# A two-layer network on one core: ScalarE copies the flattened attention sums, VectorE takes the positive part of a state-space scan, the qkv loads change queue, and the strided scores are shifted in two instructions

## The chip, the cores and the metric

The kernel runs on one core of a Trainium2 chip. The metric is the device time of one execution in microseconds (us), as a median of several.

## The reference, cut to what matters

```python
x = x + 0.5 * butterfly_ffn(layernorm(x))                 # x: (2, 2048, 256)
x = x + mamba(layernorm(x))
x = x + 0.5 * butterfly_ffn(layernorm(x))
x = x + 0.5 * moe(layernorm(x))
x = x + attention(layernorm(x))
x = x + 0.5 * moe(layernorm(x))

# mamba, 512 channels, 16 states
dt = softplus(dt @ dt_proj_w.T + dt_proj_b)               # rank 64 -> 512
h_t = exp(dt_t * A) * h_{t-1} + dt_t * u_t * B_t          # the scan
y = ((h * C).sum(states) + u * D) * silu(gate)

# attention, 16 heads of 16; mask: causal and (distance <= 128 or column % 64 == 0)
q, k, v = split(layernorm(x) @ w_qkv.T)
out = softmax(mask(q @ k.T / 4)) @ v @ w_out.T
```

## The kernel before

The stages follow each other with a barrier between them: the feed-forward blocks, the state-space block (mamba), routing and experts, the qkv block, attention, experts again, and a last combination. In the mamba block every engine walks the same list of 512 beats (8 blocks of 512 tokens, 64 beats each, one state of 128 channels to a beat): ScalarE makes the decay of a beat in one of three PSUM buffers, GpSimd the input of two beats, VectorE scans, TensorE turns and sums; other work is put at fixed beats (SLOT). The softplus is built from the absolute value and the positive part, which ScalarE both reads from PSUM, and an exponential and a logarithm. The qkv block takes 8 blocks of 512 tokens: VectorE combines the experts' rows, normalises and splits into high and low parts, TensorE projects, and SyncE alone issues all loads and stores, in one queue; q is stored as high, low, high. Attention takes 32 tiles of 128 queries, each in 4 groups of 4 heads: TensorE's scores, VectorE's row maxima and shifts, ScalarE's exponentials, then TensorE's transposes and products with v; scores against every 64th key are done for all heads at once. The sums with v are turned back into the PSUM buffer T_ps[1], which VectorE reads to normalise and which the next transposes of the probabilities write again.

Of the kernel before, what the change touches and what calls it, by code (L numbers as in the profile page):

```python
# [19 lines left out]
P = 128  # L20
# [726 lines left out]
def mamba_block(nc, g, a, x_in, proj_T, bc_T, x_out):  # L747
# [4 lines left out]
    with ExitStack() as ctx:  # L752
# [55 lines left out]
                    mean=29, pow=36, scale=36, turn=37, xdT=39, dt_proj=(40, 42, 44, 46), soften=(41, 43, 45, 47),  # L808
                    soft_exp=48, soft_log=49, make_dt=(60, 76, 92, 108), make_CB=68,
                    take_yT=(87, 103, 119, 135), y_turn=(88, 104, 120, 136), skip=(90, 106, 122, 138),  # L810
                    finish=(91, 107, 123, 139), out=(141, 175), take_out=(146, 180))
# [137 lines left out]
        def _(act):  # L949
# [19 lines left out]
            def soften(n, k):  # L969
                act.wait_ge(s["B_full"], B_FILL["dt_proj", n, k] + 1)  # L970
                wait(act, "dt_ready", IB * (n - 1) + k + 1)
                wait(act, "dtu_ready", IB * (n - 2) + k + 1)
                nc.scalar.activation(soft[:, k, :], B_ps[:], ACT.Abs, bias=b_dt[:, k:k + 1], scale=1.0)\
                    .then_inc(s["softened"], 1)
                nc.scalar.activation(dt[n % 2][:, k, :], B_ps[:], ACT.Relu, bias=b_dt[:, k:k + 1], scale=1.0)\
                    .then_inc(s["B_taken"], 1)
# [64 lines left out]
        def _(dve):  # L1041
# [65 lines left out]

            def take_out(n, pair):
                dve.wait_ge(s["x_loaded"], 16 * (n + 1))
                dve.wait_ge(s["B_full"], B_FILL["out", n, pair] + 1)  # L1110
                nc.vector.tensor_tensor(xr[:, 2 * pair:2 * pair + 2, :], B_ps[:].rearrange("p (j d) -> p j d", j=2),
                                        xr[:, 2 * pair:2 * pair + 2, :], ALU.add).then_inc(s["B_taken"], 1)
# [6 lines left out]
            for t in TIMES:  # L1119
                if 0 <= t < ALL:  # L1120
                    scan(t)
                for k in range(IB):
                    n = due(t, SLOT["skip"][k])
                    if n is not None:
                        add_skip(n, k)
                    n = due(t, SLOT["finish"][k])
                    if n is not None:
                        finish(n, k)
                for pair in range(2):
                    n = due(t, SLOT["take_out"][pair])  # L1130
                    if n is not None:
                        take_out(n, pair)
                for task, name in ((copy_xd, "copy_xd"), (square, "square"), (sums, "sums"), (mean, "mean"),
                                   (scale, "scale"), (make_CB, "make_CB")):
                    n = due(t, SLOT[name])
                    if n is not None:
                        task(n)
# [676 lines left out]
GH = 4  # L1814
# [8 lines left out]
def qkv_block(nc, g, a, qkv, x_in, done_dram, x_out, q_parts, k_parts):  # L1823
# [5 lines left out]
    with ExitStack() as ctx:  # L1829
# [24 lines left out]
        @block.sync  # L1854
        def _(sp):
            def load(i):
                if i >= NB:
                    sp.wait_ge(x_stored[i % NB], 16 * (i // NB))
                    sp.wait_ge(s["ln"], LN_OPS * (i - NB + 1))
                sp.dma_start(x[i % NB][:], tiles(x_in, i)).then_inc(x_loaded[i % NB], 16)  # L1860
                for j in range(TOPK):
                    sp.dma_start(got[i % NB][:, j], tiles(done_dram, j * NBLK + i)).then_inc(fetched[i % NB], 16)

            load(0)
            for name, t in w.items():
                sp.dma_start(t[:], a[name].rearrange("(k p) n -> p k n", p=P)).then_inc(w_in, 16)
            load(1)
            for b in range(BATCH):
                for c in range(2 * D // P):
                    sp.dma_start(k_parts[c * P:(c + 1) * P, b * SPAD:b * SPAD + P],  # L1870
                                 g["zeros"][:, 0:P]).then_inc(pad_stored, 16)

            def store(i, b):

                for n, dram, pad, order in ((0, q_parts, 0, (high[i % 2], low[i % 2], high[i % 2])),
                                            (1, k_parts, (b + 1) * P, (high[i % 2], low[i % 2]))):
                    sp.wait_ge(qk_low, 2 * KD * i + (n + 1) * KD)
                    rows = dram.rearrange("(f h s d) t -> f s h d t", f=KD, s=len(order), d=HD)
                    for f in range(KD):
                        for j, part in enumerate(order):  # L1880
                            sp.dma_start(rows[f, j][:, :, bass.ds(i * BLK + pad, BLK)], part[:, n * KD + f, :].bitcast(F32))\
                                .then_inc(stored[n][i % 2], 16)

            def store_x(i):
                sp.wait_ge(combined, 16 * (i + 1))
                sp.dma_start(tiles(x_out, i), x[i % NB][:]).then_inc(x_stored[i % NB], 16)

            store_x(0)
            for i in range(NBLK):
                if i + 2 < NBLK:  # L1890
                    load(i + 2)
                if i < LAST:
                    store_x(i + 1)
                store(i, i // BPB)
            for b in range(NB):
                sp.wait_ge(x_stored[b], 16 * len(range(b, NBLK, NB)))
            sp.wait_ge(pad_stored, 16 * BATCH * 2 * D // P)
            for n in range(2):
                for p in range(2):
                    sp.wait_ge(stored[n][p], 16 * NBLK // 2 * KD * (3 - n))  # L1900
# [12 lines left out]
        def _(dve):  # L1913
            def lows(i):
                for m in range(2 * KD):
                    dve.wait_ge(qk_taken, 2 * KD * i + m + 1)
                    if i >= 2:
                        dve.wait_ge(stored[m // KD][i % 2], 16 * KD * (3 - m // KD) * (i // 2))
                    low_part(nc.vector, low[i % 2][:, m, :], qk_ps[m][:], high[i % 2][:, m, :]).then_inc(qk_low, 1)
# [35 lines left out]
        def _(act):  # L1955
# [3 lines left out]
            def take_qk(i, b):  # L1959

                for m in range(2 * KD):
# [6 lines left out]
                    if i >= 2:  # L1968
                        act.wait_ge(stored[m // KD][i % 2], 16 * KD * (3 - m // KD) * (i // 2))
                    nc.scalar.copy(high[i % 2][:, m, :], qk_ps[m][:]).then_inc(qk_taken, 1)  # L1970

            act.wait_ge(w_in, 16 * 3)
# [3 lines left out]
            for i in range(LAST):  # L1976
                take_qk(i, i // BPB)
                take_xT(i + 1)
# [34 lines left out]
def attend_block(nc, g, a, qkv, q_parts, k_parts, x_in, x_out):  # L2013
# [9 lines left out]
    with ExitStack() as ctx:  # L2023
# [26 lines left out]
        OU = r.sb("OU", [P, NGR, P])  # L2050
        on = r.sb("on", [P, D])
# [8 lines left out]
                 "PT1_taken PV_done O_ready O_taken O_flat rdens on_ready O_turned OT_taken out_ready o_ready xr_in "  # L2060
# [6 lines left out]
        QK_IN = 16 * 8  # L2067
# [25 lines left out]
        def _(sp):  # L2093
# [6 lines left out]
            def load_qk(t, p, b):  # L2100
                wait(sp, "S_ready", NGR * (t - 1))
                for o in range(2):
                    for half in range(2):
# [4 lines left out]
                        q3 = q_parts.rearrange("(j o r) t -> o r j t", o=2, r=3 * HD)[o]  # L2108
                        sp.dma_start(qz[p][rows, :, o, :].bitcast(F32), q3[half * HD:half * HD + 2 * HD, :, bass.ds(t * P, P)])\
                            .then_inc(qk_in[p], 16)  # L2110
# [37 lines left out]
        def _(dve):  # L2148
# [31 lines left out]
            def shift_strided(t):  # L2180
                wait(dve, "str_exp", t)
                dve.wait_ge(s["shifts"], (t + 1) * NGR)
                nc.vector.scalar_tensor_tensor(
                    out=str_in[:].rearrange("p (h k) -> p h k", h=HEADS),
                    in0=Ss_ps[:].rearrange("p (h k) -> p h k", h=HEADS), scalar=0.25,
                    in1=shift[:].unsqueeze(2).to_broadcast([P, HEADS, NSTR]),
                    op0=ALU.mult, op1=ALU.add).then_inc(s["str_shifted"], 1)
# [12 lines left out]
            def normalise(t):  # L2200
                dve.wait_ge(s["O_flat"], t + 1)
                wait(dve, "on_ready", t)
                sums = T_ps[1][:].rearrange("p (h w) -> p h w", w=STRIP)
                nc.vector.reciprocal(rden[:], sums[:, :, HD]).then_inc(s["rdens"], 1)
                dve.wait_ge(s["rdens"], t + 1)
                wait(dve, "O_turned", t)
                nc.vector.tensor_tensor(on[:].rearrange("p (h d) -> p h d", h=HEADS), sums[:, :, 0:HD],
# [16 lines left out]
            def tile(t, p, b):  # L2224
                for gr in range(NGR):
                    if gr < NGR - 1:
                        maxima(t, gr + 1)
                    elif not is_last(t):
                        strided_tops(t + 1)
                        maxima(t + 1, 0)  # L2230
                    if gr == 2:
                        shift_strided(t)
# [24 lines left out]
        def _(act):  # L2257
# [14 lines left out]
            def exp_strided(t):  # L2272
                act.wait_ge(s["str_shifted"], t + 1)
# [13 lines left out]

            def take_OT(t):
# [4 lines left out]
            def tile(t, p, b):  # L2293
                for gr in range(NGR):
                    if gr == 1 and not is_first(t):
                        take_PTs(t - 1)
                    if gr == 0 and not is_first(t, 2):
                        take_OT(t - 2)
                    if gr < NGR - 1:
# [17 lines left out]
            take_PTs(LAST)  # L2317
            take_OT(LAST)

        @block.tensor  # L2320
        def _(pe):
            def scores_strided(t, p, b):
                pe.wait_ge(s["q_ready"], t + 1)
                wait(pe, "str_shifted", t)
# [23 lines left out]
            def turn_P(t, gr, c):  # L2348
# [5 lines left out]
                else:  # L2354
# [3 lines left out]
                    if gr == 2:  # L2358
                        wait(pe, "on_ready", t)
# [44 lines left out]
            def turn_O(t, taken):  # L2404
                pe.wait_ge(s["on_ready"], t + 1)
                pe.wait_ge(s["PT1_taken"], taken)
# [68 lines left out]
def attention(nc, g, a, x_in, done_dram, x_mid, x_out):  # L2475

    with ExitStack() as ctx:
# [3 lines left out]
        q_parts = nc.dram_tensor("q_parts", (3 * D, TOK), F32).ap()  # L2481
# [115 lines left out]
```

## Time and profile before

| what | value |
|---|---|
| time, median of 3 | 3292.52 us (3291.15 to 3293.94) |
| the profiled execution's own time | 3293.37 us |
| its span | 3291.6 us, mean granted clock of TensorE 0.908 |
| PE, DVE, ACT, POOL busy in the span | 81%, 58%, 52%, 42% |
| mamba block: the dA exponentials run | from 486.9 to 1281.5 us |
| qkv block: high parts of q and k are made | from 2035.4 to 2156.9 us |
| attention: the windows' exponentials run | from 2196.3 to 2730.6 us |
| DVE's 384 scans that start from a kept state, in mamba | 466.1 us busy, 63.1 us idle before them, 42.6 of it for ACT's dA |
| ACT's copies of a 128x512 PSUM tile to SBUF in attention (L2280) | 600 ns each |

A busy share over the whole span is an average over stages in which different engines set the pace, so each part of the change is read from its own stage. PE is TensorE, DVE VectorE, ACT ScalarE, POOL GpSimd and SP SyncE; L2183 is line 2183 of the kernel before. An idle time in front of an instruction is put down to what released it last.

### The profile page before, as it was taken

What the parts mean: (1) busy time and instruction counts of PE and PEld (TensorE: products, weight loads), DVE (VectorE), ACT (ScalarE), POOL (GpSimd) and SP (SyncE); (2) the same over time, 40 slices, a digit from 0 to 9 for tenths busy, and PEclk for the clock granted to TensorE, in tenths of its full rate; (3) what the DMA queues carried; (4) which work ended last, traced back from release to release, by engine and by line L of the source; (5) the groups of instructions that cost most, each with busy time, mean ns of one, the idle gap of its engine ahead of it and who ended that gap; (6) DMA issues with size and microseconds to landing.
All of it is one profiled execution on the core that took longest, in us unless ns stands there. A gap on an engine that the chain in (4) does not pass through costs nothing. (4 is left out here: it accounts for less than half of the span.)

```text
span 3291.6 us, 54380 instructions
## 1 busy us (share of the span) xinstructions
PE 2659.4 (81%) x20561; PEld 2182.1 (66%) x20624; DVE 1921.7 (58%) x3154; ACT 1724.4 (52%) x3178; POOL 1366.4 (42%) x744
## 2 busy tenths in 40 slices
PE   1797957888888886998499996748888887399993
PEld 1687825665666665797389995536666666389992
DVE  7653218888888897654533334636666665533334
ACT  1542428888998896542154542226555562254540
POOL 6110019889888895111267761000000001276750
PEclk7898978999999999997599998779999996599996
DMA  6112742233323331115323224765555556223316
GB/s 247 65 46 64 212 93 58 64 91 79 74 58 68 78 79 59 39 33 193 101 86 102 86 62 133 259 165 112 110 113 113 108 99 206 83 81 105 100 49 212
DMA packets 280768, 344.02 MB, mean 105 GB/s; under 512 B 29939, under 2 KB 222325, under 8 KB 277844
## 3 DMA queue, kind: packets, MB, share of 16 engines
q1 hardware_dynamic: 262484, 297.59, 33.8%
q0 software_dynamic: 12288, 31.60, 3.0%
q10 hardware_dynamic: 5760, 11.57, 0.9%
q8 instruction: 162, 2.65, 0.3%
q14 instruction: 74, 0.61, 0.1%
HBM read 234.37 MB, written 108.02 MB: 104 GB/s over the span
## 5 line engine op out<-in xcount | busy, mean ns | idle before, releaser
L933 POOL TENSOR_TENSOR mam_dBu<-mam_Bq,mam_dtu 128x1024 f32<-128x1024 f32 x256 | 603.0, 2387 | 36.2 <-DVE mam_h L1094 20.5
L1094 DVE TENSOR_TENSOR_SCAN mam_h<-mam_dA_ps,mam_h_last,mam_dBu 128x512 f32<-128x512 f32 x384 | 466.1, 1266 | 63.1 <-ACT mam_dA_ps L993 42.6
L1191 PE MATMUL mam_hT_ps<-g_ident,mam_h 128*128 128x128 f32 x2048 | 330.7, 297 | 73.2 <-ACT mam_hT L1006 70.2
L1191 PEld LDWEIGHTS mam_hT_ps<-g_ident,mam_h 128*128 128x128 f32 x2048 | 272.4, 196 | 163.0 <-ACT mam_hT L1006 116.9
L993 ACT ACTIVATE mam_dA_ps<-mam_dt,g_neg_A 128x512 f32<-128x512 f32 x512 | 364.8, 713 | 19.1 <-DVE mam_h L1094 17.8
L1713 ACT ACTIVATE expert_hid_high<-expert_h_ps,expert_b 128x512 fp32r<-128x512 f32 x256 | 176.1, 688 | 352.0 <-PE expert_h_ps L98 325.4
L1006 ACT COPY mam_hT<-mam_hT_ps 128x512 f32<-128x512 f32 x512 | 307.5, 601 | 62.5 <-PE mam_hT_ps L1191 62.0
L102 DVE TENSOR_TENSOR expert_hid_low<-expert_h_ps,expert_hid_high 128x512 fp32r<-128x512 f32 x256 | 177.1, 692 | 231.8 <-ACT expert_h_ps L1713 231.8
L1339 POOL TENSOR_TENSOR route_rstd<-route_mv,g_minus_half 128x4 f32<-128x4 f32 x16 | 19.4, 1214 | 678.0 <-DVE route_mv L1355 678.0
L2269 ACT ACTIVATE att_probs<-att_S_ps,att_shift 128x256 f32<-128x256 f32 x512 | 200.6, 475 | 190.9 <-DVE att_shift L2177 187.4
L96 PE MATMUL expert_y_ps<-expert_w_high,expert_hid_high 128*128 128x256 f32 x1024 | 285.9, 279 | 0.0
L97 PE MATMUL expert_y_ps<-expert_w_high,expert_hid_low 128*128 128x256 f32 x1024 | 283.5, 277 | 0.0
L98 PE MATMUL expert_y_ps<-expert_w_low,expert_hid_high 128*128 128x256 f32 x1024 | 283.3, 277 | 0.0
L1632 POOL DMA_INDIRECT done<-expert_y,g_send x128 | 127.5, 996 | 217.5 <-DVE expert_y L1746 203.2
L96 PE MATMUL expert_h_ps<-expert_xT_high,expert_w_high 128*128 128x512 f32 x512 | 201.9, 394 | 7.4 <-DVE expert_xT_low L102 7.4
L98 PE MATMUL expert_h_ps<-expert_xT_low,expert_w_high 128*128 128x512 f32 x512 | 203.4, 397 | 0.0
L97 PE MATMUL expert_h_ps<-expert_xT_high,expert_w_low 128*128 128x512 f32 x512 | 202.7, 396 | 0.0
L2173 DVE TENSOR_REDUCE att_top_w<-att_S_ps 128x4 f32<-128x1024 f32 x128 | 156.8, 1225 | 75.7 <-PE att_S_ps L2344 75.2
L1622 POOL DMA_INDIRECT expert_x<-rows,g_fetch x128 | 131.8, 1030 | 163.2 <-issue 95.9
L1746 DVE TENSOR_TENSOR expert_y<-expert_y_ps,expert_b 128x256 f32<-128x256 f32 x128 | 54.5, 426 | 239.9 <-PE expert_y_ps L98 239.9
L97 PEld LDWEIGHTS expert_y_ps<-expert_w_high,expert_hid_low 128*128 128x128 f32 x1024 | 192.6, 188 | 0.1
L98 PEld LDWEIGHTS expert_y_ps<-expert_w_low,expert_hid_high 128*128 128x128 f32 x1024 | 192.5, 188 | 0.0
(312 smaller groups left out, 6748.1 us busy)
## 6 DMA issues: line engine op xcount, KB each, us to landing
mam_Bq<-bc_T SPq DMA_DIRECT2D x32, 1024.0 KB, 12.9
att_Kw<-k_parts SPq DMA_DIRECT2D x128, 256.0 KB, 4.9
proj_T<-inp_o SPq DMA_DIRECT2D x16, 1024.0 KB, 6.1
done<-g_zeros SPq DMA_DIRECT2D x32, 512.0 KB, 7.7
expert_w<-in_fc_T_dram SPq DMA_DIRECT2D x16, 1024.0 KB, 5.1
expert_w<-in_fc_dram SPq DMA_DIRECT2D x16, 1024.0 KB, 5.7
att_qz<-q_parts SPq DMA_DIRECT2D x128, 128.0 KB, 5.5
mam_hs<-proj_T SPq DMA_DIRECT2D x8, 1030.0 KB, 6.1
```

The source lines that it names most:

```text
L96: nc.tensor.matmul(out, lhs[0], rhs[0], start=start, stop=False)
L97: nc.tensor.matmul(out, lhs[1], rhs[0], start=False, stop=False)
L98: return nc.tensor.matmul(out, lhs[0], rhs[1], start=False, stop=stop)
L102: return engine.tensor_tensor(low, x, high.bitcast(F32), ALU.subtract)
L933: nc.gpsimd.tensor_tensor(dBu[b // 2 % NB][:], Bq[q][:, m:m + 2, :], dtu[:, k:k + 1, :].to_broadcast([P, 2, BLK]), ALU.mult)\
L993: nc.scalar.activation(dA_ps[b % NA][:], dt[c % 2][:, k, :], ACT.Exp, scale=g["neg_A"][:, k, st:st + 1]).then_inc(s["dA_ready"], 1)
L1006: nc.scalar.copy(hT[e % NT_][:], hT_ps[e % NP][:]).then_inc(s["hT_taken"], 1)
L1094: nc.vector.tensor_tensor_scan(h[U % NH][:, m, :], dA_ps[b % NA][:], dBu[b // 2 % NB][:, m % 2, :], first, ALU.mult, ALU.add).then_inc(s[" ...
L1191: t = nc.tensor.transpose(hT_ps[e % NP][:, j * P:(j + 1) * P], flat[:, tile * QS + j::NTB], g["ident"][:])
L1713: nc.scalar.activation(h, h_ps[n % NHP][:], ACT.Relu, bias=b1[e % 2][:, m:m + 1], scale=1.0)\
L2173: nc.vector.tensor_reduce(top_w[:, h], S_ps[gr % 2][:], AX.X, ALU.max).then_inc(s["tops"], 1)
L2269: nc.scalar.activation(probs[gr][:, h, :], S_ps[gr % 2][:, h, :], ACT.Exp, bias=shift[:, hh:hh + 1], scale=0.25).then_inc(s["exp_done"], 1)
```

## The change

In attention ScalarE copies the turned-back sums from T_ps[1] to a new SBUF tile, flat; VectorE normalises from flat, and the transposes that reuse T_ps[1] wait for that copy and no longer for the normalised rows. The strided scores are shifted for 12 heads ahead of the maxima of the last group and for 4 heads behind them. In the mamba block VectorE computes the positive part, at beats of its own, and the projections and what follows them are spread over more beats. In the qkv block ScalarE issues the loads on its own queue, and q is stored as high and low only; attention's loads of q take three pieces in place of two to build the same tile. The diff, without bookkeeping of names and sizes:

```diff

```

## Rows read from the trace of the kernel before

**Rows 1.** Timeline of one attention tile: start, us, engine, line, operation [idle before, releaser].

```profile
2338.55 1.22 DVE L2173 TENSOR_REDUCE att_top_w<-att_S_ps 128x4 f32<-128x1024 f32 x1 [0.67 <-PE att_S_ps L2344]
...
2340.10 0.69 DVE L2183 SCALAR_TENSOR_TENSOR att_str_in<-att_Ss_ps,att_shift 128x512 f32<-128x512 f32 x1
...
2340.93 0.37 PE L2325 MATMUL att_Ss_ps<-att_smask,att_ones 1*128 1x512 bf16 x1 [0.83 <-DVE att_str_in L2183]
...
2344.87 1.57 ACT L2269 ACTIVATE att_probs<-att_S_ps,att_shift 128x256 f32<-128x256 f32 x4 [2.21 <-DVE att_shift L2177]
...
2345.64 0.63 PE L2363 MATMUL att_T_ps<-g_ident,att_probs 128*128 128x128 f32 x4 [0.91 <-DVE att_on L2207]
```

**Rows 2.** Groups by line in the qkv stage (2020 to 2188 us): busy, mean | idle before.

```profile
L1935 DVE SCALAR_TENSOR_TENSOR qkv_x<-qkv_got,g_share,qkv_x 128x256 f32<-128x256 f32 x61 | 25.6, 480 | 27.8 <-DMA qkv_got<-done 27.0
```

**Rows 3.** Timeline of the mamba stage around the positive parts.

```profile
664.68 0.72 ACT L975 ACTIVATE mam_dt<-mam_B_ps,mam_b_dt 128x512 f32<-128x512 f32 x1
...
666.54 2.46 DVE L1094 TENSOR_TENSOR_SCAN mam_h<-mam_dA_ps,mam_h_last,mam_dBu 128x512 f32<-128x512 f32 x2 [0.94 <-ACT mam_dA_ps L993]
```

More of the change, by code:

```diff
@@ L807, in mamba_block @@
         SLOT = dict(conv=(-14, -5, 0, 12), take_conv=(-10, -1, 4, 16), silu=17, x_proj=21, copy_xd=26, square=27, sums=28,
-                    mean=29, pow=36, scale=36, turn=37, xdT=39, dt_proj=(40, 42, 44, 46), soften=(41, 43, 45, 47),
-                    soft_exp=48, soft_log=49, make_dt=(60, 76, 92, 108), make_CB=68,
+                    mean=29, pow=36, scale=36, turn=37, xdT=39, dt_proj=(40, 43, 46, 49), soften=(41, 44, 47, 50),
+                    relu=(42, 45, 48, 51), soft_exp=52, soft_log=53, make_dt=(60, 76, 92, 108), make_CB=68,
                     take_yT=(87, 103, 119, 135), y_turn=(88, 104, 120, 136), skip=(90, 106, 122, 138),
-                    finish=(91, 107, 123, 139), out=(141, 175), take_out=(146, 180))
+                    finish=(91, 107, 123, 139), out=(141, 179), take_out=(146, 184))
         AHEAD, T_LAG, EVAC_LAG, C_LAG = NA - 1, 5, 6, 8
@@ L971, in soften @@
                 wait(act, "dt_ready", IB * (n - 1) + k + 1)
-                wait(act, "dtu_ready", IB * (n - 2) + k + 1)
                 nc.scalar.activation(soft[:, k, :], B_ps[:], ACT.Abs, bias=b_dt[:, k:k + 1], scale=1.0)\
                     .then_inc(s["softened"], 1)
-                nc.scalar.activation(dt[n % 2][:, k, :], B_ps[:], ACT.Relu, bias=b_dt[:, k:k + 1], scale=1.0)\
-                    .then_inc(s["B_taken"], 1)
             def soft_exp(n):
@@ L1106, in finish, with relu @@
                     .then_inc(s["A_taken"], 1)
+            def relu(n, k):
+                dve.wait_ge(s["softened"], IB * n + k + 1)
+                wait(dve, "dtu_ready", IB * (n - 2) + k + 1)
+                nc.vector.tensor_scalar(dt[n % 2][:, k, :], B_ps[:], b_dt[:, k:k + 1], 0.0, ALU.add, ALU.max)\
+                    .then_inc(s["B_taken"], 1)
             def take_out(n, pair):
@@ L1122, in _ @@
                 for k in range(IB):
+                    n = due(t, SLOT["relu"][k])
+                    if n is not None:
+                        relu(n, k)
                     n = due(t, SLOT["skip"][k])
@@ L1855, in _ @@
         def _(sp):
[L1856 to L1864, printed above, removed]
             for name, t in w.items():
                 sp.dma_start(t[:], a[name].rearrange("(k p) n -> p k n", p=P)).then_inc(w_in, 16)
-            load(1)
             for b in range(BATCH):
@@ L1873, in store @@
             def store(i, b):
-                for n, dram, pad, order in ((0, q_parts, 0, (high[i % 2], low[i % 2], high[i % 2])),
-                                            (1, k_parts, (b + 1) * P, (high[i % 2], low[i % 2]))):
+                for n, dram, pad in ((0, q_parts, 0), (1, k_parts, (b + 1) * P)):
                     sp.wait_ge(qk_low, 2 * KD * i + (n + 1) * KD)
-                    rows = dram.rearrange("(f h s d) t -> f s h d t", f=KD, s=len(order), d=HD)
+                    rows = dram.rearrange("(f h s d) t -> f s h d t", f=KD, s=2, d=HD)
                     for f in range(KD):
-                        for j, part in enumerate(order):
+                        for j, part in enumerate((high[i % 2], low[i % 2])):
                             sp.dma_start(rows[f, j][:, :, bass.ds(i * BLK + pad, BLK)], part[:, n * KD + f, :].bitcast(F32))\
@@ L1899, in _ @@
                 for p in range(2):
-                    sp.wait_ge(stored[n][p], 16 * NBLK // 2 * KD * (3 - n))
+                    sp.wait_ge(stored[n][p], 16 * NBLK // 2 * KD * 2)
         @block.gpsimd
@@ L1917, in lows @@
                     if i >= 2:
-                        dve.wait_ge(stored[m // KD][i % 2], 16 * KD * (3 - m // KD) * (i // 2))
+                        dve.wait_ge(stored[m // KD][i % 2], 16 * KD * 2 * (i // 2))
                     low_part(nc.vector, low[i % 2][:, m, :], qk_ps[m][:], high[i % 2][:, m, :]).then_inc(qk_low, 1)
@@ L1968, in take_qk, with load @@
                     if i >= 2:
-                        act.wait_ge(stored[m // KD][i % 2], 16 * KD * (3 - m // KD) * (i // 2))
+                        act.wait_ge(stored[m // KD][i % 2], 16 * KD * 2 * (i // 2))
                     nc.scalar.copy(high[i % 2][:, m, :], qk_ps[m][:]).then_inc(qk_taken, 1)
+            def load(i):
+                if i >= NB:
+                    act.wait_ge(x_stored[i % NB], 16 * (i // NB))
+                    act.wait_ge(s["ln"], LN_OPS * (i - NB + 1))
+                act.dma_start(x[i % NB][:], tiles(x_in, i)).then_inc(x_loaded[i % NB], 16)
+                for j in range(TOPK):
+                    act.dma_start(got[i % NB][:, j], tiles(done_dram, j * NBLK + i)).then_inc(fetched[i % NB], 16)
+            load(0)
+            load(1)
             act.wait_ge(w_in, 16 * 3)
@@ L1976, in _ @@
             for i in range(LAST):
+                if i + 2 < NBLK:
+                    load(i + 2)
                 take_qk(i, i // BPB)
@@ L2050, in attend_block @@
         OU = r.sb("OU", [P, NGR, P])
+        flat = r.sb("flat", [P, HEADS, STRIP])
         on = r.sb("on", [P, D])
@@ L2059, in attend_block @@
                  "tops shifts exp_done str_shifted str_exp str_turned PTs_taken turned0 turned1 PT0_taken "
-                 "PT1_taken PV_done O_ready O_taken O_flat rdens on_ready O_turned OT_taken out_ready o_ready xr_in "
+                 "PT1_taken PV_done O_ready O_taken O_flat flat_taken rdens on_ready O_turned OT_taken out_ready o_ready xr_in "
                  "stored").split()
@@ L2066, in attend_block @@
         N_IN = 7
-        QK_IN = 16 * 8
+        QK_IN = 16 * 10
         def wait(eng, name, value):
@@ L2106, in load_qk @@
                         sp.dma_start(Kw[p][rows, :, :].bitcast(F32), k[:, :, bass.ds(t * P + b * P, W2)]).then_inc(qk_in[p], 16)
-                        q3 = q_parts.rearrange("(j o r) t -> o r j t", o=2, r=3 * HD)[o]
-                        sp.dma_start(qz[p][rows, :, o, :].bitcast(F32), q3[half * HD:half * HD + 2 * HD, :, bass.ds(t * P, P)])\
-                            .then_inc(qk_in[p], 16)
+                    q2 = q_parts.rearrange("(j o r) t -> o r j t", o=2, r=2 * HD)[o]
+                    for to, fr, n in ((0, 0, 2 * HD), (2 * HD, HD, HD), (3 * HD, 0, HD)):
+                        sp.dma_start(qz[p][o * 64 + to:o * 64 + to + n, :, o, :].bitcast(F32),
+                                     q2[fr:fr + n, :, bass.ds(t * P, P)]).then_inc(qk_in[p], 16)
             sp.wait_ge(s["zeroed"], 2)
@@ L2178, in maxima, with shift_strided @@
                                                op0=ALU.mult, op1=ALU.min).then_inc(s["shifts"], 1)
-            def shift_strided(t):
+            def shift_strided(t, lo, hi):
                 wait(dve, "str_exp", t)
[L2182 to L2187, printed above, removed]
+                dve.wait_ge(s["shifts"], t * NGR + hi)
+                h = slice(lo * GH, hi * GH)
+                ins = nc.vector.scalar_tensor_tensor(
+                    out=str_in[:].rearrange("p (h k) -> p h k", h=HEADS)[:, h],
+                    in0=Ss_ps[:].rearrange("p (h k) -> p h k", h=HEADS)[:, h], scalar=0.25,
+                    in1=shift[:, h].unsqueeze(2).to_broadcast([P, (hi - lo) * GH, NSTR]),
+                    op0=ALU.mult, op1=ALU.add)
+                ins.then_inc(s["str_shifted"], 1)
             def take_PT0(t, gr):
@@ L2200, in normalise @@
             def normalise(t):
-                dve.wait_ge(s["O_flat"], t + 1)
+                dve.wait_ge(s["flat_taken"], t + 1)
                 wait(dve, "on_ready", t)
-                sums = T_ps[1][:].rearrange("p (h w) -> p h w", w=STRIP)
-                nc.vector.reciprocal(rden[:], sums[:, :, HD]).then_inc(s["rdens"], 1)
+                nc.vector.reciprocal(rden[:], flat[:, :, HD]).then_inc(s["rdens"], 1)
                 dve.wait_ge(s["rdens"], t + 1)
                 wait(dve, "O_turned", t)
-                nc.vector.tensor_tensor(on[:].rearrange("p (h d) -> p h d", h=HEADS), sums[:, :, 0:HD],
+                nc.vector.tensor_tensor(on[:].rearrange("p (h d) -> p h d", h=HEADS), flat[:, :, 0:HD],
                                         rden[:].unsqueeze(2).to_broadcast([P, HEADS, HD]), ALU.mult)\
@@ L2225, in tile @@
                 for gr in range(NGR):
+                    if gr == 2:
+                        shift_strided(t, 0, 3)
                     if gr < NGR - 1:
@@ L2231, in tile @@
                     if gr == 2:
-                        shift_strided(t)
+                        shift_strided(t, 3, 4)
                         if is_first(t):
@@ L2272, in exp_strided @@
             def exp_strided(t):
-                act.wait_ge(s["str_shifted"], t + 1)
+                act.wait_ge(s["str_shifted"], 2 * (t + 1))
                 wait(act, "str_turned", t)
@@ L2286, in take_PTs, with take_flat @@
                 nc.scalar.copy(PTs[:].rearrange("p h c -> p (h c)"), T_ps[1][:]).then_inc(s["PTs_taken"], 1)
+            def take_flat(t):
+                act.wait_ge(s["O_flat"], t + 1)
+                wait(act, "on_ready", t)
+                nc.scalar.copy(flat[:].rearrange("p h w -> p (h w)"), T_ps[1][:]).then_inc(s["flat_taken"], 1)
             def take_OT(t):
@@ L2298, in tile @@
                         take_OT(t - 2)
+                    if gr == 3 and not is_first(t):
+                        take_flat(t - 1)
                     if gr < NGR - 1:
@@ L2317, in _ @@
             take_PTs(LAST)
+            take_flat(LAST)
             take_OT(LAST)
@@ L2323, in scores_strided @@
                 pe.wait_ge(s["q_ready"], t + 1)
-                wait(pe, "str_shifted", t)
+                wait(pe, "str_shifted", 2 * t)
                 nc.tensor.matmul(Ss_ps[:], ones[0:1, :], smask[0:1, bass.ds((t - b * QT) * NSTR, NSTR)]
@@ L2358, in turn_P @@
                     if gr == 2:
-                        wait(pe, "on_ready", t)
+                        wait(pe, "flat_taken", t)
                     if gr == 3:
@@ L2405, in turn_O @@
                 pe.wait_ge(s["on_ready"], t + 1)
+                pe.wait_ge(s["flat_taken"], t + 1)
                 pe.wait_ge(s["PT1_taken"], taken)
@@ L2480, in attention @@
                    v=r.sb("v", [P, BATCH * (QT + 1) * VROW + STRIP - VW]))
-        q_parts = nc.dram_tensor("q_parts", (3 * D, TOK), F32).ap()
+        q_parts = nc.dram_tensor("q_parts", (2 * D, TOK), F32).ap()
         k_parts = nc.dram_tensor("k_parts", (2 * D, BATCH * SPAD), F32).ap()
```

2 lines of the change are left out of this document (removed).

## The prediction

> The change acts in three stages. In attention TensorE runs almost without a break and sets the pace. Twice in a tile it stands still for VectorE: 0.83 us for the shifted strided scores and 0.91 us for the normalised rows [rows 1]. The second wait should nearly vanish, since a ScalarE copy of this size takes 0.60 us and fits into the 2.21 us in which ScalarE idles just before [rows 1]; the following transposes then run close behind their exponentials, so I count 0.75 us of the 0.91. Of the first, the twelve-head part should fit into VectorE's 0.67 us of idling before the last maxima, and the four-head part should take about 0.3 us in place of 0.69, an estimate from its size: 0.35 us saved [rows 1]. Over some 31 tiles that is 31 x 1.1 = 34 us.
>
> In the qkv stage VectorE idles 27.0 us for the experts' rows, which queue behind the stores [rows 2]. A queue of their own and a third less of q to store should recover about half, 12 us; what limits it is VectorE's own work.
>
> In the mamba stage ScalarE loses 32 positive parts of 0.72 us, and VectorE, which is nearly full there, gains as many of about 0.7 us: 22 us more work, against idle gaps such as the 0.94 us before a scan [rows 3]. I expect these gaps and those at the exponential and logarithm to close, for a net gain of 4 us, uncertain by 15 either way.
>
> Sum: 34 + 12 + 4 = 50 us, so 3292.5 - 50 = about 3242 us. The strongest way to end slower: the 22 us on VectorE come in full and the delayed softplus starves GpSimd for 15 us more, while in attention another wait on TensorE takes the place of the two removed, giving about 3315 us. I predict 3243 us, 3220 to 3274 in 8 cases of 10; chances 0.92 faster, 0.04 the same, 0.04 slower.

## The result, and the profile after

The diff, cut to its core (counters of semaphores and lists of names left out):

```diff
         SLOT = dict(conv=(-14, -5, 0, 12), take_conv=(-10, -1, 4, 16), silu=17, x_proj=21, copy_xd=26, square=27, sums=28,
-                    mean=29, pow=36, scale=36, turn=37, xdT=39, dt_proj=(40, 42, 44, 46), soften=(41, 43, 45, 47),
-                    soft_exp=48, soft_log=49, make_dt=(60, 76, 92, 108), make_CB=68,
+                    mean=29, pow=36, scale=36, turn=37, xdT=39, dt_proj=(40, 43, 46, 49), soften=(41, 44, 47, 50),
+                    relu=(42, 45, 48, 51), soft_exp=52, soft_log=53, make_dt=(60, 76, 92, 108), make_CB=68,
                     take_yT=(87, 103, 119, 135), y_turn=(88, 104, 120, 136), skip=(90, 106, 122, 138),
-                    finish=(91, 107, 123, 139), out=(141, 175), take_out=(146, 180))
+                    finish=(91, 107, 123, 139), out=(141, 179), take_out=(146, 184))
...
                 wait(act, "dt_ready", IB * (n - 1) + k + 1)
-                wait(act, "dtu_ready", IB * (n - 2) + k + 1)
                 nc.scalar.activation(soft[:, k, :], B_ps[:], ACT.Abs, bias=b_dt[:, k:k + 1], scale=1.0)\
                     .then_inc(s["softened"], 1)
-                nc.scalar.activation(dt[n % 2][:, k, :], B_ps[:], ACT.Relu, bias=b_dt[:, k:k + 1], scale=1.0)\
-                    .then_inc(s["B_taken"], 1)
...
+            def relu(n, k):
+                dve.wait_ge(s["softened"], IB * n + k + 1)
+                wait(dve, "dtu_ready", IB * (n - 2) + k + 1)
+                nc.vector.tensor_scalar(dt[n % 2][:, k, :], B_ps[:], b_dt[:, k:k + 1], 0.0, ALU.add, ALU.max)\
+                    .then_inc(s["B_taken"], 1)
+
             def take_out(n, pair):
...
                 for k in range(IB):
+                    n = due(t, SLOT["relu"][k])
+                    if n is not None:
+                        relu(n, k)
                     n = due(t, SLOT["skip"][k])
...
         def _(sp):
-            def load(i):
-                if i >= NB:
-                    sp.wait_ge(x_stored[i % NB], 16 * (i // NB))
-                    sp.wait_ge(s["ln"], LN_OPS * (i - NB + 1))
-                sp.dma_start(x[i % NB][:], tiles(x_in, i)).then_inc(x_loaded[i % NB], 16)
-                for j in range(TOPK):
-                    sp.dma_start(got[i % NB][:, j], tiles(done_dram, j * NBLK + i)).then_inc(fetched[i % NB], 16)
-
-            load(0)
             for name, t in w.items():
                 sp.dma_start(t[:], a[name].rearrange("(k p) n -> p k n", p=P)).then_inc(w_in, 16)
-            load(1)
             for b in range(BATCH):
...
-                for n, dram, pad, order in ((0, q_parts, 0, (high[i % 2], low[i % 2], high[i % 2])),
-                                            (1, k_parts, (b + 1) * P, (high[i % 2], low[i % 2]))):
+                for n, dram, pad in ((0, q_parts, 0), (1, k_parts, (b + 1) * P)):
                     sp.wait_ge(qk_low, 2 * KD * i + (n + 1) * KD)
-                    rows = dram.rearrange("(f h s d) t -> f s h d t", f=KD, s=len(order), d=HD)
+                    rows = dram.rearrange("(f h s d) t -> f s h d t", f=KD, s=2, d=HD)
                     for f in range(KD):
-                        for j, part in enumerate(order):
+                        for j, part in enumerate((high[i % 2], low[i % 2])):
                             sp.dma_start(rows[f, j][:, :, bass.ds(i * BLK + pad, BLK)], part[:, n * KD + f, :].bitcast(F32))\
...
             for i in range(NBLK):
-                if i + 2 < NBLK:
-                    load(i + 2)
                 if i < LAST:
...
-                    sp.wait_ge(stored[n][p], 16 * NBLK // 2 * KD * (3 - n))
+                    sp.wait_ge(stored[n][p], 16 * NBLK // 2 * KD * 2)
...
                     if i >= 2:
-                        dve.wait_ge(stored[m // KD][i % 2], 16 * KD * (3 - m // KD) * (i // 2))
+                        dve.wait_ge(stored[m // KD][i % 2], 16 * KD * 2 * (i // 2))
                     low_part(nc.vector, low[i % 2][:, m, :], qk_ps[m][:], high[i % 2][:, m, :]).then_inc(qk_low, 1)
...
                     if i >= 2:
-                        act.wait_ge(stored[m // KD][i % 2], 16 * KD * (3 - m // KD) * (i // 2))
+                        act.wait_ge(stored[m // KD][i % 2], 16 * KD * 2 * (i // 2))
                     nc.scalar.copy(high[i % 2][:, m, :], qk_ps[m][:]).then_inc(qk_taken, 1)
+            def load(i):
+                if i >= NB:
+                    act.wait_ge(x_stored[i % NB], 16 * (i // NB))
+                    act.wait_ge(s["ln"], LN_OPS * (i - NB + 1))
+                act.dma_start(x[i % NB][:], tiles(x_in, i)).then_inc(x_loaded[i % NB], 16)
+                for j in range(TOPK):
+                    act.dma_start(got[i % NB][:, j], tiles(done_dram, j * NBLK + i)).then_inc(fetched[i % NB], 16)
+
+            load(0)
+            load(1)
             act.wait_ge(w_in, 16 * 3)
...
             for i in range(LAST):
+                if i + 2 < NBLK:
+                    load(i + 2)
                 take_qk(i, i // BPB)
...
         OU = r.sb("OU", [P, NGR, P])
+        flat = r.sb("flat", [P, HEADS, STRIP])
         on = r.sb("on", [P, D])
...
-                        q3 = q_parts.rearrange("(j o r) t -> o r j t", o=2, r=3 * HD)[o]
-                        sp.dma_start(qz[p][rows, :, o, :].bitcast(F32), q3[half * HD:half * HD + 2 * HD, :, bass.ds(t * P, P)])\
-                            .then_inc(qk_in[p], 16)
+                    q2 = q_parts.rearrange("(j o r) t -> o r j t", o=2, r=2 * HD)[o]
+                    for to, fr, n in ((0, 0, 2 * HD), (2 * HD, HD, HD), (3 * HD, 0, HD)):
+                        sp.dma_start(qz[p][o * 64 + to:o * 64 + to + n, :, o, :].bitcast(F32),
+                                     q2[fr:fr + n, :, bass.ds(t * P, P)]).then_inc(qk_in[p], 16)
...
-            def shift_strided(t):
+            def shift_strided(t, lo, hi):
                 wait(dve, "str_exp", t)
-                dve.wait_ge(s["shifts"], (t + 1) * NGR)
-                nc.vector.scalar_tensor_tensor(
-                    out=str_in[:].rearrange("p (h k) -> p h k", h=HEADS),
-                    in0=Ss_ps[:].rearrange("p (h k) -> p h k", h=HEADS), scalar=0.25,
-                    in1=shift[:].unsqueeze(2).to_broadcast([P, HEADS, NSTR]),
-                    op0=ALU.mult, op1=ALU.add).then_inc(s["str_shifted"], 1)
+                dve.wait_ge(s["shifts"], t * NGR + hi)
+                h = slice(lo * GH, hi * GH)
+                ins = nc.vector.scalar_tensor_tensor(
+                    out=str_in[:].rearrange("p (h k) -> p h k", h=HEADS)[:, h],
+                    in0=Ss_ps[:].rearrange("p (h k) -> p h k", h=HEADS)[:, h], scalar=0.25,
+                    in1=shift[:, h].unsqueeze(2).to_broadcast([P, (hi - lo) * GH, NSTR]),
+                    op0=ALU.mult, op1=ALU.add)
+                ins.then_inc(s["str_shifted"], 1)
...
             def normalise(t):
-                dve.wait_ge(s["O_flat"], t + 1)
+                dve.wait_ge(s["flat_taken"], t + 1)
                 wait(dve, "on_ready", t)
-                sums = T_ps[1][:].rearrange("p (h w) -> p h w", w=STRIP)
-                nc.vector.reciprocal(rden[:], sums[:, :, HD]).then_inc(s["rdens"], 1)
+                nc.vector.reciprocal(rden[:], flat[:, :, HD]).then_inc(s["rdens"], 1)
                 dve.wait_ge(s["rdens"], t + 1)
                 wait(dve, "O_turned", t)
-                nc.vector.tensor_tensor(on[:].rearrange("p (h d) -> p h d", h=HEADS), sums[:, :, 0:HD],
+                nc.vector.tensor_tensor(on[:].rearrange("p (h d) -> p h d", h=HEADS), flat[:, :, 0:HD],
                                         rden[:].unsqueeze(2).to_broadcast([P, HEADS, HD]), ALU.mult)\
...
                 for gr in range(NGR):
+                    if gr == 2:
+                        shift_strided(t, 0, 3)
                     if gr < NGR - 1:
...
                     if gr == 2:
-                        shift_strided(t)
+                        shift_strided(t, 3, 4)
                         if is_first(t):
...
             def exp_strided(t):
-                act.wait_ge(s["str_shifted"], t + 1)
+                act.wait_ge(s["str_shifted"], 2 * (t + 1))
                 wait(act, "str_turned", t)
...
                 nc.scalar.copy(PTs[:].rearrange("p h c -> p (h c)"), T_ps[1][:]).then_inc(s["PTs_taken"], 1)
+
+            def take_flat(t):
+                act.wait_ge(s["O_flat"], t + 1)
+                wait(act, "on_ready", t)
+                nc.scalar.copy(flat[:].rearrange("p h w -> p (h w)"), T_ps[1][:]).then_inc(s["flat_taken"], 1)
...
                         take_OT(t - 2)
+                    if gr == 3 and not is_first(t):
+                        take_flat(t - 1)
                     if gr < NGR - 1:
...
                 pe.wait_ge(s["q_ready"], t + 1)
-                wait(pe, "str_shifted", t)
+                wait(pe, "str_shifted", 2 * t)
                 nc.tensor.matmul(Ss_ps[:], ones[0:1, :], smask[0:1, bass.ds((t - b * QT) * NSTR, NSTR)]
...
                     if gr == 2:
-                        wait(pe, "on_ready", t)
+                        wait(pe, "flat_taken", t)
                     if gr == 3:
...
                 pe.wait_ge(s["on_ready"], t + 1)
+                pe.wait_ge(s["flat_taken"], t + 1)
                 pe.wait_ge(s["PT1_taken"], taken)
...
                    v=r.sb("v", [P, BATCH * (QT + 1) * VROW + STRIP - VW]))
-        q_parts = nc.dram_tensor("q_parts", (3 * D, TOK), F32).ap()
+        q_parts = nc.dram_tensor("q_parts", (2 * D, TOK), F32).ap()
         k_parts = nc.dram_tensor("k_parts", (2 * D, BATCH * SPAD), F32).ap()
```

The kernel took 3245.16 us after the change (median of 4, 3236.49 to 3247.61) against 3293.23 us before (median of 4, 3291.15 to 3298.71). The ratio is 0.9847, with an interval from 0.9825 to 0.9869: 1.5% faster, 48 us by the medians.

Barriers separate the stages, so the time can be followed stage by stage. The next lines are from the views of two tiles of the kernel after: how many instructions, their shortest, median and longest time in ns, and the starts of the first and the last one.

```profile
L1091 DVE TENSOR_TENSOR_SCAN mam_h<-mam_dA_ps,mam_h_last,mam_dBu x384: 1251/1259/1284, 589.5 to 1276.3; 128x512 f32<-128x512 f32 x192
...
L1091 DVE TENSOR_TENSOR_SCAN mam_h<-mam_dA_ps,mam_dBu x128: 1190/1199/1226, 492.5 to 989.2; 128x512 f32<-128x512 f32 x128
...
L2279 ACT ACTIVATE att_probs<-att_S_ps,att_shift x512: 464/474/494, 2174.2 to 2676.4; 128x256 f32<-128x256 f32 x171
```

Read like this, the three stretches in which the change acts are, in us:

| kernel | mamba: first to last scan | last scan to the first window's exponential (the qkv block lies in it) | attention: first to last exponential of a window |
|---|---|---|---|
| before | 793.0 | 912.6 | 534.3 |
| after | 783.8 | 897.9 | 502.2 |
| ScalarE's copy of the sums alone | 793.8 | 910.5 | 511.8 |
| strided scores in two instructions alone | 794.2 | 911.5 | 524.8 |
| qkv loads on ScalarE's queue alone | 794.3 | 919.4 | 533.4 |
| q stored as high and low alone | 797.5 | 892.4 | 533.7 |
| new beats alone | 790.5 | 913.3 | 533.4 |
| positive part on VectorE at the old beats | 801.0 | 914.8 | 535.7 |

Where a kernel does not touch a stretch, its length shows the scatter of a single trace: 793.0 to 797.5, 910.5 to 914.8 and 533.4 to 535.7. The whole change takes 9.2, 14.7 and 32.1 us off the three. They add up to 56 us, more than the 48 of the medians, since the profiled execution is the fastest of its four (3236.49 us, 56.9 less than the profiled one before). So the lengths of the stages may make the change some us larger than it is.

The timeline of an attention tile after the change answers to [rows 1]; the columns are the same.

```profile
2307.75 0.55 DVE L2191 SCALAR_TENSOR_TENSOR att_str_in<-att_Ss_ps,att_shift 128x384 f32<-128x384 f32 x1
...
2308.50 1.23 DVE L2180 TENSOR_REDUCE att_top_w<-att_S_ps 128x4 f32<-128x1024 f32 x1 [0.20 <-PE att_S_ps L2362]
...
2310.12 0.29 DVE L2191 SCALAR_TENSOR_TENSOR att_str_in<-att_Ss_ps,att_shift 128x128 f32<-128x128 f32 x1
...
2310.55 0.37 PE L2343 MATMUL att_Ss_ps<-att_smask,att_ones 1*128 1x512 bf16 x1 [0.50 <-DVE att_str_in L2191]
...
2313.41 0.59 ACT L2301 COPY att_flat<-att_T_ps 128x512 f32<-128x512 f32 x1 [0.81 <-PE att_T_ps L2419]
...
2314.32 0.66 PE L2381 MATMUL att_T_ps<-g_ident,att_probs 128*128 128x128 f32 x4
...
2314.49 1.57 ACT L2279 ACTIVATE att_probs<-att_S_ps,att_shift 128x256 f32<-128x256 f32 x4 [0.49 <-DVE att_shift L2184]
...
2315.93 0.60 ACT L2290 COPY att_PT<-att_T_ps 128x512 f32<-128x512 f32 x1
...
2316.68 0.41 PE L2427 MATMUL att_T_ps<-g_ident,att_on 128*128 128x128 f32 x2 [0.79 <-ACT att_PT L2290]
```

The twelve heads' shift takes 0.55 us, and VectorE's idle time before the maxima falls from 0.67 to 0.20 us. The four heads' shift takes 0.29 us in place of 0.69, and TensorE waits 0.50 us for it in place of 0.83. ScalarE's copy takes 0.59 us inside its former idle time, which falls from 2.21 to 0.49 us ahead of the exponentials. The transposes of the probabilities no longer wait at all. A new wait of 0.79 us stands in front of the transposes of the normalised rows: ScalarE's copy of the second probabilities comes behind 1.57 us of exponentials. A tile takes 15.9 us (from 2300.78 to 2316.68, between two such transposes) where it took 16.9.

The list of waits over the attention stage, who waited for whom, in us in total, times, longest; before:

```profile
PE att_T_ps L2363 <- DVE att_on L2207: 26.8, 30, 0.9
...
PE att_Ss_ps L2325 <- DVE att_str_in L2183: 24.7, 30, 0.8
...
PE att_T_ps L2416 <- issue: 13.9, 29, 0.6
```

and after:

```profile
PE att_T_ps L2427 <- ACT att_PT L2290: 23.3, 30, 0.8
...
PE att_Ss_ps L2343 <- DVE att_str_in L2191: 14.6, 30, 0.5
```

TensorE loses 26.8, 10.1 and 13.9 us of waiting (the last ahead of the output projection, 0.46 us a time) and gains 23.3.

In the qkv block the group of [rows 2] nearly stops waiting, and another wait appears (list of waits, 2025 to 2138 us, after):

```profile
ACT qkv_high L1963 <- DMA k_parts<-qkv_low: 13.9, 5, 5.5
...
DVE qkv_x L1928 <- DMA qkv_got<-done: 1.9, 1, 1.9
```

In the mamba stage the rows that answer to [rows 3] show VectorE's positive part, and scans behind it without a gap (timeline after):

```profile
667.26 0.72 DVE L1108 TENSOR_SCALAR mam_dt<-mam_B_ps,mam_b_dt 128x512 f32<-128x512 f32 x1
...
667.90 3.62 DVE L1091 TENSOR_TENSOR_SCAN mam_h<-mam_dA_ps,mam_h_last,mam_dBu 128x512 f32<-128x512 f32 x3
```

### The profile page after: what moved, and what is told of

Same layout as the page of the kernel before. It is cut to its first block and busy times, and to the rows that moved or that the text cites. A ratio compares the mean times of both kernels' runs of the same rounds, so it can differ in the third digit from the quotient of the medians.

```text
span 3234.7 us, 54719 instructions
## 1 busy us (share of the span) xinstructions
PE 2647.2 (82%) x20624; PEld 2176.9 (67%) x20624; DVE 1941.9 (60%) x3218; ACT 1728.5 (53%) x3178; POOL 1357.7 (42%) x744
## 5 line engine op out<-in xcount | busy, mean ns | idle before, releaser
L990 ACT ACTIVATE mam_dA_ps<-mam_dt,g_neg_A 128x512 f32<-128x512 f32 x512 | 359.9, 703 | 26.3 <-DVE mam_h L1091 24.7
L96 PEld LDWEIGHTS expert_y_ps<-expert_w_high,expert_hid_high 128*128 128x128 f32 x1024 | 192.3, 188 | 0.1
```

The lines of the kernel that those rows point to most:

```text
L96: nc.tensor.matmul(out, lhs[0], rhs[0], start=start, stop=False)
L990: nc.scalar.activation(dA_ps[b % NA][:], dt[c % 2][:, k, :], ACT.Exp, scale=g["neg_A"][:, k, st:st + 1]).then_inc(s["dA_ready"], 1)
```

## Experiments

Each kernel is the one before with one part of the change. Between them they hold every part; the two parts of the mamba block were not run together without the rest.

### ScalarE's copy of the turned-back sums alone

```diff
-                dve.wait_ge(s["O_flat"], t + 1)
-                sums = T_ps[1][:].rearrange("p (h w) -> p h w", w=STRIP)
+                dve.wait_ge(s["flat_taken"], t + 1)
+                sums = flat
...
+                    if gr == 3 and not is_first(t):
+                        take_flat(t - 1)
...
-                        wait(pe, "on_ready", t)
+                        wait(pe, "flat_taken", t)
```

> The kernel before with ScalarE's copy of the turned-back sums alone; the strided scores are still shifted in one instruction, and the other stages are as before. The attention stage (first to last exponential of a window) lasts 534.3 us before and 502.2 us after the whole change, 32.1 us less. Theory: TensorE loses the wait of 0.91 us for the normalised rows and the 0.46 us ahead of the output projection, and gains one of about 0.79 us for ScalarE's copy of the second probabilities, so the stage should shorten by about 0.6 us in each of 31 tiles, 18 to 22 us, and the kernel by as much. Rival: the copy hands back the whole removed wait, 27 us or more, and the split shift little; or the copy pays nothing alone, since VectorE's shift still holds the same chain (under 8 us).

Measured: 3273.62 us, ratio 0.9936 (0.9920 to 0.9953), some 21 us faster; the attention stage is 22.5 us shorter. The list of waits of that stage:

```profile
PE att_T_ps L2418 <- ACT att_PT L2281: 25.1, 31, 0.8
PE att_Ss_ps L2334 <- DVE att_str_in L2184: 25.0, 31, 0.8
```

The wait for the normalised rows is gone and the new one for ScalarE's copy of the probabilities is there, while the wait for the strided scores is untouched. The first theory's figure holds; the rivals, 27 us or more and under 8, do not.

### The strided scores in two instructions alone

```diff
+                    if gr == 2:
+                        shift_strided(t, 0, 3)
                     if gr < NGR - 1:
                         maxima(t, gr + 1)
...
-                        shift_strided(t)
+                        shift_strided(t, 3, 4)
```

> The kernel before with the strided scores shifted in two instructions alone. Theory: TensorE's wait for the shifted scores is 24.7 us in all before and 14.6 us after the whole change, and everything behind it in a tile follows, so the attention stage should shorten by 10 to 12 us, and the sum with the copy alone should be the 32 us of both. Rival: the two parts only pay together, the split alone gives under 5 us because the wait for the normalised rows takes up what it frees.

Measured: 3284.57 us, ratio 0.9972 (0.9956 to 0.9987), some 9 us faster; the attention stage is 9.5 us shorter. Its waits:

```profile
PE att_T_ps L2367 <- DVE att_on L2209: 25.9, 30, 0.9
...
PE att_Ss_ps L2329 <- DVE att_str_in L2184: 14.7, 30, 0.7
```

Here the wait for the scores falls as in the whole change and the other stays. The two parts add up: 22.5 + 9.5 = 32.0 us, and the whole change has 32.1.

### The qkv loads on ScalarE's queue alone

```diff
-                sp.dma_start(x[i % NB][:], tiles(x_in, i)).then_inc(x_loaded[i % NB], 16)
+                act.dma_start(x[i % NB][:], tiles(x_in, i)).then_inc(x_loaded[i % NB], 16)
...
-                    sp.dma_start(got[i % NB][:, j], tiles(done_dram, j * NBLK + i)).then_inc(fetched[i % NB], 16)
+                    act.dma_start(got[i % NB][:, j], tiles(done_dram, j * NBLK + i)).then_inc(fetched[i % NB], 16)
```

> The kernel before with the qkv block's loads issued by ScalarE on its own queue, q still stored as high, low, high. The qkv stage (first to last high part) lasts 121.5 us before and 103.2 us after the whole change, 18.3 us less. Theory A (the queue): the loads no longer stand behind the stores, VectorE's 27.0 us of waiting for the experts' rows go, and the stage shortens by 12 to 18 us. Theory B (the volume): the stores move at about 200 GB/s in both traces and set the stage, so without the 4.2 MB less of q the stage shortens by under 6 us, and ScalarE waits longer for stores to finish.

Measured: 3301.48 us, ratio 1.0019 (1.0003 to 1.0034), some 6 us slower; the stretch with the qkv block is 6.8 us longer. Theory B holds, and more: the part costs. From first to last high part (2040.8 to 2159.6 us) 118.8 us pass where 121.5 did, but what is saved there comes back behind it, while the last stores drain. The waits of the block:

```profile
ACT qkv_high L1958 <- DMA k_parts<-qkv_low: 25.7, 6, 5.8
...
ACT qkv_high L1958 <- DMA q_parts<-qkv_high: 11.6, 5, 3.5
...
DVE qkv_x L1923 <- DMA qkv_got<-done: 1.9, 1, 1.9
```

VectorE's wait for the loads falls from 27.0 to 1.9 us, and ScalarE waits 37.3 us for the stores of earlier blocks to leave its buffers.

### q stored as high and low alone

```diff
-                for n, dram, pad, order in ((0, q_parts, 0, (high[i % 2], low[i % 2], high[i % 2])),
-                                            (1, k_parts, (b + 1) * P, (high[i % 2], low[i % 2]))):
+                for n, dram, pad in ((0, q_parts, 0), (1, k_parts, (b + 1) * P)):
...
+                    for to, fr, n in ((0, 0, 2 * HD), (2 * HD, HD, HD), (3 * HD, 0, HD)):
+                        sp.dma_start(qz[p][o * 64 + to:o * 64 + to + n, :, o, :].bitcast(F32),
+                                     q2[fr:fr + n, :, bass.ds(t * P, P)]).then_inc(qk_in[p], 16)
```

> The kernel before with q stored as high and low only, and attention building its tile of q from three pieces; SyncE still issues the qkv block's loads in the queue of the stores. From the first high part of the qkv block to the first exponential of attention the time is 160.9 us before, 166.1 us with the loads alone on ScalarE's queue, and 144.4 us after the whole change. Theory (the volume): 4.2 MB less of stores at the 200 GB/s of the traces' plateaus are 21 us, so this alone gives 15 to 21 us in that stretch and as much in the kernel, at least as much as both parts together, and the queue adds nothing or costs. Rival (both are needed): with the loads still behind the stores VectorE keeps most of its 27.0 us of waiting for the experts' rows, and this alone gives under 9 us. Attention itself should not change by more than 2 us from the ten loads in place of eight.

Measured: 3276.29 us, ratio 0.9946 (0.9929 to 0.9963), some 18 us faster; the stretch with the qkv block is 20.2 us shorter, and attention has its old length (533.7 us). The theory of the volume holds, though the number of stores falls with the bytes (from 80 of 256 KB to 64), and no run tells the two apart. VectorE still waits for its rows, 14.6 us in all:

```profile
DVE qkv_x L1934 <- DMA qkv_got<-done: 14.6, 5, 3.9
```

The two parts of the qkv block together give 20.2 - 6.8 = 13.4 us less by this sum, and the whole change has 14.7.

### The new beats of the mamba block alone

```diff
-                    mean=29, pow=36, scale=36, turn=37, xdT=39, dt_proj=(40, 42, 44, 46), soften=(41, 43, 45, 47),
-                    soft_exp=48, soft_log=49, make_dt=(60, 76, 92, 108), make_CB=68,
+                    mean=29, pow=36, scale=36, turn=37, xdT=39, dt_proj=(40, 43, 46, 49), soften=(41, 44, 47, 50),
+                    soft_exp=52, soft_log=53, make_dt=(60, 76, 92, 108), make_CB=68,
```

> The kernel before with only the beats of the mamba block changed (projections of dt at 40, 43, 46, 49 and the exponential and logarithm four beats later); ScalarE still takes the positive part. From the first to the last scan the stage lasts 793.0 us before and 783.8 us after the whole change, 9.2 us less. Theory: what pays is that ScalarE is rid of the positive parts, so the beats alone give 3 us or less. Rival: spreading the softplus over more beats is what pays, 6 to 10 us.

Measured: 3293.99 us, ratio 0.9994 (0.9983 to 1.0005); the stage is 2.5 us shorter, within the scatter. The rival of 6 to 10 us falls.

### The positive part on VectorE at the old beats

```diff
-                nc.scalar.activation(dt[n % 2][:, k, :], B_ps[:], ACT.Relu, bias=b_dt[:, k:k + 1], scale=1.0)\
-                    .then_inc(s["B_taken"], 1)
...
+                nc.vector.tensor_scalar(dt[n % 2][:, k, :], B_ps[:], b_dt[:, k:k + 1], 0.0, ALU.add, ALU.max)\
+                    .then_inc(s["B_taken"], 1)
...
...
-                    mean=29, pow=36, scale=36, turn=37, xdT=39, dt_proj=(40, 42, 44, 46), soften=(41, 43, 45, 47),
+                    mean=29, pow=36, scale=36, turn=37, xdT=39, dt_proj=(40, 42, 44, 46), soften=(41, 43, 45, 47), relu=(41, 43, 45, 47),
```

> The kernel before with the positive part on VectorE, at the beats at which ScalarE did it (41, 43, 45, 47); the exponential and the logarithm stay at 48 and 49. To the end of the last scan the mamba stage is 7.4 us shorter after the whole change, and the beats alone moved it by nothing (1283.8 against 1283.7 us). Theory: the relief of ScalarE is what pays, so this alone gives 4 to 10 us. Rival: VectorE gets 22 us of work into a stretch in which the old beats leave it no room, so this alone gives nothing or costs up to 10 us, and only both together pay.

Measured: 3301.07 us, ratio 1.0025 (1.0015 to 1.0034), some 8 us slower; the stage is 8.0 us longer. The theory falls and the rival holds. A wait of the stage before the change:

```profile
DVE mam_h L1094 <- ACT mam_dA_ps L993: 62.9, 64, 2.0
```

in this kernel:

```profile
DVE mam_h L1091 <- ACT mam_dA_ps L990: 37.3, 37, 2.3
...
DVE mam_dt L1108 <- ACT mam_soft L972: 11.5, 21, 1.4
```

and after the whole change, with a wait of GpSimd for the logarithm:

```profile
POOL mam_dt L919 <- ACT mam_soft L982: 40.8, 8, 20.2
DVE mam_h L1091 <- ACT mam_dA_ps L990: 36.9, 33, 2.4
```

```profile
L1108 DVE TENSOR_SCALAR mam_dt<-mam_B_ps,mam_b_dt 128x512 f32<-128x512 f32 x28 | 20.5, 731 | 0.6 <-ACT mam_soft L972 0.5
```

(The last line is from the groups by line: busy, mean | idle before.) Both kernels bring VectorE's wait for ScalarE's decays from 62.9 us to some 37. At the old beats VectorE stands at the positive part in the same beat in which ScalarE is still at the absolute value, and waits 11.5 us (at 21 of 28); at the new beats, one behind it, 0.5 us.

## Why the prediction of 3243 us was right, and which steps in it were wrong

**The main cause is attention: 32.1 us by the traces, some 30 by the ratios of its two parts, of the 48.** TensorE sets the pace there (busy 461.8 of the 534.3 us before), and the change takes waits off it. With ScalarE's copy of the turned-back sums alone the kernel took 3273.62 us (ratio 0.9936) and the attention stage shrank from 534.3 to 511.8 us; with the strided scores shifted in two instructions alone it took 3284.57 us (ratio 0.9972) and the stage 524.8 us. 22.5 + 9.5 is the 32.1 us of both.

**The copy: forecast 0.75 us a tile, measured 22.5 / 31 = 0.73, on another path.** The forecast let the transposes of the probabilities run up against their exponentials and so give back a part of the 0.91 us. They do not wait at all now. What holds TensorE instead is one step later: the transposes of the normalised rows wait 0.79 us for ScalarE's copy of the second probabilities, which stands behind 1.57 us of exponentials in ScalarE's order. The wait of 0.46 us ahead of the output projection, which the forecast did not count, went away too. So the size came out right in part by luck: 0.91 and 0.46 us of waiting removed and 0.79 us new make 0.58 us, and the remaining 0.15 us is no wait at all: by the traces TensorE's busy time in the stage fell too, from 461.8 to 457.5 us with the copy alone, half of it at the output projection (33.1 to 30.9 us).

**The split shift: forecast 0.35 us a tile, measured 9.5 / 31 = 0.31.** The mechanism was the forecast one: twelve heads' 0.55 us fit into an idle time of 0.67, four heads take 0.29 us in place of 0.69, and TensorE's wait falls from 24.7 to 14.6 us.

**The qkv block: forecast 12 us, measured 14.7, for the wrong reason.** The step that failed is that VectorE's 27.0 us of waiting for the experts' rows, queued behind the stores, were the price, that a queue of their own would recover a good part of them, and that VectorE's own work was the limit (it was busy 86.3 of the 132.0 us from 2030 to 2162 us before). With the loads on ScalarE's queue alone that wait fell to 1.9 us, and the kernel became some 6 us slower (3301.48 us, ratio 1.0019): ScalarE then waited 37.3 us for stores to finish. With q stored twice in place of three times and the loads left where they were, the kernel became some 18 us faster (3276.29 us, ratio 0.9946), and the block's stretch 20.2 us shorter. That is 4.2 MB less (a third of the 12.6 MB of 3 x 256 rows of 4096 numbers) in 20.2 us, about 208 GB/s; between 2098 and 2104 us of the trace before, where only stores are in flight, the rate is 199 to 203 GB/s. So the stores set the pace of this block, and storing less is what paid; bytes and number of stores fell together, by a fifth of all stores of q and k, and are not told apart. The Trainium skill says in DMA: Bandwidth & Descriptors, under Issuing engines are not separate DMA queues, that transfers started by different engines run on the same 16 DMA engines and interleave, so that a second issuing engine only saves the time to issue. The trace agrees: with the loads on their own queue, between 2083 and 2086 us they move 0.21 MB and the stores beside them 0.39 MB, 130 GB/s in place of some 200. Why the queue alone costs 6 us, and not nothing, stays open beyond that. In the change as it stands some 5 of the 20 us that the smaller store gives are lost again, by single traces.

**The mamba stage: forecast 4 us, uncertain by 15; about 9 by the trace, and only from both parts together.** From the first scan to the end of the last (794.2 us before, 785.1 after) VectorE's busy time rose by 14.4 us, with 20.5 us of positive parts in it, and its idle time fell by 23.5, as it lost 26 us of waiting for ScalarE's decays (62.9 to 36.9 us). So idle gaps closed as forecast, if only in part (103.0 to 79.6 us). Left out of the forecast was that the beats decide: with the positive part moved and the beats as before, the kernel became some 8 us slower (3301.07 us, ratio 1.0025), as VectorE came to most of the positive parts before ScalarE had finished the absolute value and waited 11.5 us in all; with the beats alone it did not move (ratio 0.9994). The fear that the later softplus would starve GpSimd came true in part: GpSimd waited for it once before, 20.0 us ahead of the first block, and after the change in each of the 8 blocks, 40.8 us in all. But this did not lengthen the stage. Behind the first scan VectorE's waits for GpSimd, together with those that the trace puts down to nothing, came to 31.0 us before and 29.6 after; they have to be taken together, as the same wait of 2.99 us in a block is put down to GpSimd before (at 728.07 us) and to nothing after (at 725.38 us). Which of the new beats matters, the positive part one beat behind the absolute value or the wider spacing, was not tried apart. The size rests on single traces, whose scatter is 793.0 to 797.5 us for the same code. The ratios of the four other parts taken alone, which make some 42 us, leave about 9 of the whole change's 50 (0.0153 of 3293 us) for it; but each of these five ratios is uncertain by 5 to 7 us, so they do not tell this remainder from nothing.

## What to carry to other kernels

When one engine sets the pace, add up all its waits, and look which engine's order will hold it next once one is taken away: here a copy queued behind exponentials took most of a removed wait back. A long wait for a load is no proof that a queue of its own will help; where the stores set the pace, as here, the wait moved to the engine that reuses their buffers, and only storing less paid. Work moved to another engine that shares a schedule needs its place in that schedule moved too: the same move was 8 us slower at the old beats and, by the trace, paid some 9 at the new ones.

## What the runs showed of the hardware that was not expected

Splitting one VectorE instruction of 512 columns (0.69 us) into 384 and 128 cost 0.55 + 0.29 = 0.84 us, only 0.15 us more in sum.

The stores of q and k keep the DMA engines only about half busy. The view of stretches ends with TensorE's granted clock, the DMA share (the time of all packets as a share of the time of 16 engines, so that it can pass 1) and the rate in GB/s; in the kernel before, where nothing but these stores is in flight:

```profile
2101.00:2104.00 3.00, 3.00 (x24) 2.86 (x23) 2.86 (x8) 0.79 (x3) 0.00 (x0) 1.00 0.52 203
```

and in the kernel with the loads on ScalarE's queue, where loads are in flight beside the stores in all three lines:

```profile
2083.00:2086.00 3.00, 3.00 (x13) 2.40 (x12) 1.81 (x10) 1.82 (x4) 1.01 (x1) 0.86 0.53 200
2086.00:2089.00 3.00, 3.00 (x25) 2.86 (x24) 1.62 (x4) 0.00 (x0) 0.00 (x0) 1.00 0.53 199
...
2095.00:2098.00 3.00, 2.48 (x6) 2.01 (x7) 2.90 (x8) 0.00 (x0) 0.00 (x0) 0.50 1.07 391
```

Alone the stores run at 203 GB/s with a share of 0.52, which is 8.3 of 16 engines. The packets of the trace say the same: 99 packets of 2 KB start in a microsecond, each takes 84 ns, and there are never fewer than 8 and mostly 8 or 9 in flight. Loads beside the stores can raise the rate to 391 GB/s and the share to 1.07 (last line), but at other times they only share the 200 GB/s with the stores (first two lines). The Trainium skill says in DMA: Bandwidth & Descriptors, under Why a DMA increments its semaphore by 16 and not by 1, that the number of engines for one transfer is the largest up to 16 that divides the outermost dimension of both sides; the target of these stores is outermost 8 heads, which would be 8 engines of 16. The share of 0.52 and the 8 packets in flight agree, but no run here stores the same bytes in another shape, so this cause is argued and not shown. Packets of 1 KB, of transfers with an outermost dimension of 128, also fly mostly 8 or 9 at a time just behind such stores (between 2097 and 2099 us before); that they are what the same 8 engines have left to do is not shown either.
